# TensorE's expert loop: 16 tiles a pass instead of 8, with the expert words carried in registers

## The diff under test

TensorE's loop now holds 16 steps (two rounds of 8) and makes 7 passes in place of 14. Two registers, allocated ahead of the loop, keep one word each from pass to pass; a round needs its own word and, for its first steps, that of the round before. The word of the next round is loaded in the fourth step of a round, between the first and the second product of that step. At the head of the loop, and once behind the first load, the registers are copied to fresh ones. The matmuls, their operands, their order and their waits stay as they were, and so do the other engines.

```diff
-            def step(s, k, w1, w2):
+            def step(s, k, w1, w2, between=lambda: None):
...
                     count_slots(1)
+                between()
                 if not known or 0 <= s - 3 < NS:
                     second_product(s - 3, (k - 3) % 8, w2, first=known and s - 3 < 2)
...
             ROUNDS = NS // 8
-            with pe.Fori(PEEL // 8, ROUNDS) as i:
-                w = words_of(i - 1, 2)
-                for k in range(8):
-                    step(i * 8 + k, k, offset_of(w[(k + 7) // 8], (k - 1) % 8), offset_of(w[(k + 5) // 8], (k - 3) % 8))
+            assert (ROUNDS - PEEL // 8) % 2 == 0
+            held = [pe.alloc_register(f"word{u}") for u in range(2)]
+
+            def load_word(u, n):
+                pe.reg_load(held[u], EWD[0:1, ds(n, 1)])
+
+            load_word(0, PEEL // 8)
+            load_word(1, PEEL // 8 - 1)
+            with pe.Fori(0, (ROUNDS - PEEL // 8) // 2) as i:
+                word = [pe.snap(held[u]) for u in range(2)]
+                for u in range(2):
+                    r = i * 2 + (PEEL // 8 + u)
+                    for k in range(8):
+                        step(r * 8 + k, k, offset_of(word[u if k >= 1 else 1 - u], (k - 1) % 8), offset_of(word[u if k >= 3 else 1 - u], (k - 3) % 8),
+                             between=lambda: load_word(1 - u, r + 1) if k == 3 else None)
+                        if k == 3 and u == 0:
+                            word[1] = pe.snap(held[1])
```

## What the kernel has to compute

```python
def attention(x, W_qkv, W_out, b_out):            # x: 2 x 4096 x 256
    q, k, v = jnp.split(jnp.einsum('bnd,ed->bne', x, W_qkv), 3, axis=-1)
    q, k = jax.nn.relu(q) + EPS, jax.nn.relu(k) + EPS
    kv = jnp.einsum('bnd,bne->bde', k, v)
    z = 1.0 / (jnp.einsum('bnd,bd->bn', q, k.sum(axis=1)) + EPS)
    return jnp.einsum('bne,fe->bnf', jnp.einsum('bnd,bde,bn->bne', q, kv, z), W_out) + b_out

def experts(x, router_w, w1, w2):                 # 8 experts, hidden width 512
    top_vals, top_idx = jax.lax.top_k(jnp.einsum('btd,ed->bte', x, router_w), 2)
    top_w = jax.nn.softmax(top_vals, axis=-1)
    h = jnp.square(jax.nn.relu(jnp.einsum('nd,edh->enh', xf, w1)))
    y = jnp.einsum('enh,ehd->end', h, w2)
    y_sel = y[top_idx, token]                     # the two experts of each token
    return sum over the two of top_w * y_sel

x = layernorm(x + attention(x, ...))
x = layernorm(x + experts(x, ...))
```

## The kernel as it stood

| what | value |
|---|---|
| time, median of 3 runs | 834.01 us (830.29 to 834.39) |
| profiled execution, its own time | 831.41 us |
| span of the profiled execution | 829.7 us |
| TensorE matmul busy | 703.3 us, 85% of the span |
| VectorE busy | 600.2 us, 72% |
| GpSimd busy | 426.8 us, 51% |
| ScalarE busy | 391.4 us, 47% |
| chain of waits: L713 and L729, the two products | 22% and 21% of the span |

### Profiler output for the unedited kernel

One profiled execution on the slowest core, in us unless ns is written; L12 is line 12 of the kernel. 1 busy time (PEld: TensorE's weight loads), 2 busy tenths in 40 slices (PEclk: granted clock), 3 DMA queues, 4 the chain that ended last, 5 costly groups with the idle time before them and its releaser, 6 DMA issues.

```text
span 829.7 us, 21259 instructions
## 1 busy us (share of the span) xinstructions
PE 703.3 (85%) x7111; PEld 627.4 (76%) x7112; DVE 600.2 (72%) x1822; ACT 391.4 (47%) x679; POOL 426.8 (51%) x392
## 2 busy tenths in 40 slices
PE   5987878888779883689999999999999999999463
PEld 4876766666568762579999999999999989899242
DVE  5566575789896499689565556565889998998276
ACT  1223424533311045555555555555576767666144
POOL 0243444343317777224777777734566665666332
PEclk9999999999978998799999999999999999999688
DMA  8950000299702222322444444324344445542774
GB/s 277 362 178 1 0 1 1 68 337 336 224 1 91 103 104 97 105 78 91 149 154 141 146 136 151 137 81 131 111 139 150 144 153 157 166 130 74 253 248 158
DMA packets 92799, 115.38 MB, mean 139 GB/s; under 512 B 7874, under 2 KB 82766, under 8 KB 92752
## 3 DMA queue, kind: packets, MB, share of 16 engines
q1 hardware_dynamic: 79792, 80.95, 32.0%
q0 software_dynamic: 12960, 33.84, 11.0%
HBM read 53.65 MB, written 62.94 MB: 141 GB/s over the span
## 4 chain that ended last, share of the span: by engine, by line
PE 60%; DVE 18%; POOL 9%; issue 6%; DMA 3%; ACT 3%; SPq 0%; DVEq 0%; ACTq 0%; POOLq 0%
PE PS L713 22%; PE PS L729 21%; POOL x_slots L447 8%; PE PS L690 4%; PE PS L603 4%; PE PS L575 3%; PE PS L589 2%; PE PS L557 2%; DVE XR L1019 2%; DMA W<-y_rows 1%; DVE KS L1073 1%; DVE VAR L1111 1%; DVE XR L1033 1%; DVE X L1135 1%; PE PS L541 1%
## 5 line engine op out<-in xcount | busy, mean ns | idle before, releaser
L713 PE MATMUL PS<-Qb,W 128*128 128x128 f16 x3408 | 214.4, 220 | 11.6 <-DVE Qb L1410 7.7
L454 POOL DMA_INDIRECT y_rows<-Qb,YID x142 | 145.3, 1024 | 150.6 <-ACT Qb L904 134.3
L729 PE MATMUL PS<-W,Qb 128*128 x1704 | 209.1, 273 | 0.0
L713 PEld LDWEIGHTS PS<-Qb,W 128*128 x3408 | 195.9, 98 | 15.7 <-issue 13.2
L729 PEld LDWEIGHTS PS<-W,Qb 128*128 128x128 f16 x1704 | 160.6, 98 | 16.7 <-DVE Qb L1436 0.3
L447 POOL DMA_INDIRECT x_slots<-X,IDX x128 | 129.8, 1014 | 57.6 <-issue 38.7
L884 ACT ACTIVATE Qb<-PS 128x512 f32<-128x512 f32 x142 | 84.7, 597 | 140.9 <-PE PS L713 136.9
L1410 DVE COPY Qb<-PS 128x512 f16<-128x512 f16 x142 | 59.9, 422 | 82.7 <-PE PS L690 82.3
L1436 DVE TENSOR_TENSOR Qb<-Qb 128x512 f16<-128x512 f32 x142 | 108.3, 763 | 4.9
L890 ACT ACTIVATE Qb<-Qb 128x512 f32<-128x512 f32 x142 | 89.4, 630 | 4.5
L575 PE MATMUL PS<-WKR,XT 128*128 128x264 f32 x384 | 61.0, 317 | 20.9 <-issue 7.8
(11 more groups left out here) (199 smaller groups left out, 971.9 us busy)
## 6 DMA issues: line engine op xcount, KB each, us to landing
x_slots<-PADROW SPq DMA_DIRECT2D x2, 9230.0 KB, 48.0
Qb<-x_slots SPq DMA_DIRECT2D x71, 260.0 KB
X<-in_L_attn_x_dram SPq DMA_DIRECT2D x16, 512.0 KB, 8.3
KS<-y_rows SPq DMA_DIRECT2D x32, 256.0 KB
W<-y_rows SPq DMA_DIRECT2D x16, 512.0 KB, 5.7
W<-in_L_ffn_w_dram SPq DMA_DIRECT2D x14, 512.0 KB, 8.7
out_dram<-STG SPq DMA_DIRECT2D x8, 512.0 KB, 3.3
out_dram<-KS SPq DMA_DIRECT2D x8, 512.0 KB, 3.2
```

The costliest lines, as they stand in the source:

```text
L454: nc.gpsimd.indirect_dma_start(out=y_rows, out_offset=bass.IndirectOffsetOnAxis(ap=YID[:, j % 16, :], axis=0), in_=YS[:, v, :], in_offset= ...
L713: last = nc.tensor.matmul(PS[:, 2 + v % 4, hc * P:(hc + 1) * P], w1_block(w, c, wp, hc), XTF[:, v % 2, (2 * c + xp) * P:(2 * c + xp + 1) * P],
L729: last = nc.tensor.matmul(PS[:, 6 + v % 2, 0:D], HHL[:, v % 2, hp, c * P:(c + 1) * P], w2_block(w, c, wp), start=(n == 0), stop=(n == 3 * ...
```

## Measured

New time over old: 0.9908, so faster.

| | before | after |
|---|---|---|
| time, median of 11 runs each | 833.36 us (829.65 to 837.63) | 825.94 us (819.62 to 834.38) |
| ratio, with its 95% interval | | 0.9908 (0.9883 to 0.9933) |
| profiled execution, its span | 829.7 us | 820.8 us |
| TensorE's loop, from its first product at L713 to the one behind its exit | 410.17 to 745.67: 335.50 us | 409.03 to 736.73: 327.70 us |

The change makes the kernel 0.92% faster, 0.0092 x 833.36 = 7.7 us. The ratio leaves out one run after the change, of 834.38 us, which is over 1.5% above the fastest. The two traced executions differ by 8.9 us in span: the loop is 7.8 us shorter, what stands ahead of it 1.1 us, and what follows it takes 84.0 us before and 84.1 us after.

The account below looks back on a forecast made before the run. The prediction took TensorE to set the loop's pace, with VectorE limiting the larger gain. Between 4.9 us (jump) and 9.8 us (loads) it chose 5.5 us less: 834.0 - 5.5 = 828.5 us, between 823.5 and 835.

Parts of the forecast that it names:

- idle lumps of 0.70 us: TensorE idle ahead of the first product, once per pass of 8 tiles; read as its own sequencer at the pass head.
- waits for VectorE's copies: Late in the loop VectorE is busy 55.56 of 60 us, so part of the time won becomes waits; no size given.
- the jump back: At the head of a pass: if the jump is what costs, half the lumps go, 7 x 0.70 = 4.9 us.
- the word loads: At the head of a pass: if the loads are what costs, all lumps go, 14 x 0.70 = 9.8 us.
- likeliest case: Whole kernel: 5.5 us less, 834.0 - 5.5 = 828.5 us; chance 0.57 for faster by over 0.5%.
- 14 lumps: One 0.70 us lump for each of the loop's 14 passes, of which the change leaves 7.
- The way to a slower time: Mid-round loads and costlier jumps add 14 x 0.70 us while 7 x 0.70 go at most: 839 us; slower 0.11.
- loads that stall in the middle of a round: Each of 14 mid-round loads holds the sequencer longer than the queued matmuls cover, adding 14 x 0.70 us.
- dearer jumps of a body twice as long: The 7 remaining jumps back, with a loop body twice as long, cost twice as much.

## Review

### Why the time fell by 7.7 us, and where the prediction was off

The forecast was 828.5 us, 5.5 us less, between 823.5 and 835; the kernel after takes 825.94 us against 833.36, a ratio of 0.9908 (0.9883 to 0.9933).

**The main cause.** At the head of each pass of 8 tiles TensorE lost 0.89 us, and most of that was the load of two expert words: while its sequencer, the part that issues its instructions, loads them (0.55 us), it issues nothing else. With the loads alone moved a round ahead, between two products, and all 14 passes kept, the kernel took 827.29 us (ratio 0.9926) and the loss at a head was 0.26 us, the jump and the register copies there together. With the longer pass alone, and the loads still at each round's head, it took 830.99 us (ratio 0.9973), and rounds without any jump still lost 0.49 us. In the loop's own length the two parts give 5.8 and 2.3 us, the whole change 7.8. By the times alone the interval of the longer pass holds no change, and that of the loads alone (0.9904 to 0.9949) overlaps that of the whole change, so the split between the parts rests on the traces. The two costs measured apart, 0.26 for a jump and 0.49 for loads without one, come to 0.75 of the 0.89 us; that each alone is partly covered by work already issued is argued.

**Read rightly: the idle lumps belong to TensorE's own instruction stream.** The prediction took the idle lumps of 0.70 us, one a pass ahead of a first product (L713), for the sequencer's, whatever name they bore. At nine of the 13 jumps back the profile put them down to VectorE, at four to issue. The copy by VectorE had ended 2.2 to 3.2 us before the waiting product, and with VectorE's program untouched and only the loads moved, the lumps shrank at every pass, under either name.

**Read rightly: TensorE bounds the loop, and a part comes back.** The prediction expected that waits for VectorE's copies would take back part of the time won. Of the 9.4 us won at the heads 1.6 us were given back at other steps. About 1.2 us of it are waits for VectorE, which is busy for 56 of 60 us late in the loop: products that start 0.06 us behind the end of its copy or split lost 1.09 us before and 2.30 us after. The rest is the load at its new place, 0.67 us, less 0.3 us elsewhere.

**The step that missed: the size of the jump against the loads.** The forecast named two costs at a head: the jump back, where half of the lumps would go for 4.9 us, and the word loads, where all would go for 9.8 us. Its likeliest case, 5.5 us less, stood close to the jump's. The jump alone costs 0.26 us of 0.89, and the loads the larger part. The case of the loads was nearer: 9.4 us were won at the heads, before 1.6 came back. Both cases lie inside the stated range, so the range held whichever was true; the experiments tell them apart, the time of the whole change does not. The Trainium skill (Runtime: NRT & Kernel Launch, Instruction fetch mechanics) puts a register load at about 200 ns a register, where it speaks of the runtime's own loads ahead of a kernel. The loads of this kernel, from a table in SBUF, take longer: 0.30 us for one word and about 0.55 us for two. Ahead of the transposes they added 0.24 and 0.43 us to their step.

**A second size that was off: the lump itself.** The idle column gave 0.70 us; from the starts of successive first products a head cost 0.89 us. The recorded end of the transposes overlaps the start of the first product by some 0.2 us, and a wait hides in that overlap first. The forecast also counted 14 lumps, where the loop jumps back 13 times before and 6 times after.

**The way to a slower time did not come.** The prediction feared loads that stall in the middle of a round, and dearer jumps of a body twice as long. The first exists at another place: between the two products 14 loads cost 0.66 us together, and nothing (-0.01 us) in the kernel with the loads alone moved; ahead of the transposes they cost 3.30 us, which is what the choice of the place avoids. The second is not there: a taken jump takes the sequencer 0.22 us with 8 tiles in the body and with 16. The loss at a head is 0.37 us after the change against 0.26 with 8 tiles, but 0.19 in another kernel of 16 tiles a pass, which copies one register at the head in place of two; so the length of the body does not set it. That the register work at the head does is read from this one pair. Either way 6 heads take 2.20 us and 13 take 3.38, and the longer pass still gives 1.2 us once the loads are moved. The Trainium skill (Runtime: NRT & Kernel Launch, Instruction fetch mechanics) says that a taken branch stalls where its target is not among the instructions already fetched. No such fetch is seen here: before the change, after it and with the loads alone moved, no packet of the instruction queues moves within 3 us of a jump back.

**What the place does.** The loaded word need not be used for the load to cost. Where it was loaded in a round's first step between the products and first used one step later, the wait came right behind the load, ahead of a product that does not use the word: 0.46 us or more at each pass head, where the address arithmetic behind the load is longer too (0.9 us against 0.3). In the middle of a pass a load of 0.30 us at that place cost nothing, and loads of 1.00 to 1.07 us cost 0.53 to 0.60 us. So a load holds up what is issued behind it, and is free only where the work already issued lasts longer. In the fourth step, between the products, that margin is small: the load alone cost 0.04 us at most, and the load with a register copy of about 0.1 us behind it 0.06 to 0.13 us.

### What to carry to other kernels

When an engine that sets the pace loses the same time once a pass, test the jump and the head's register loads one at a time: here the jump alone cost 0.26 of 0.89 us and the loads alone 0.49, and a longer loop body alone gave 2.3 us in the loop but a ratio (0.9973) that its interval does not tell from 1. Put such a load in the middle of the pass, behind a long batch of queued matmuls, and check the steps by their starts, since a loss of up to 0.3 us does not show in the idle column. Look at the records of the engine's own loads and branches too, which give the length of each. Load one word if one is enough.

### What the runs showed of the hardware beyond what was expected

A word loaded from SBUF into a register of TensorE takes its sequencer 0.30 to 0.47 us, two words in one instruction 0.53 to 0.77 us, and in one execution five loads of one word took 0.97 to 1.07 us; no other instruction of the sequencer starts meanwhile. Ahead of four transposes one word added 0.24 us to its step (0.20 without the step that also waited for VectorE) and two words 0.43 us, though the words were used only four steps later. Between two products of 24 and 12 matmuls, in the fourth step of a round, one word added nothing (-0.01 us over 14), and 0.09 us in the rounds that copied the register behind it (0.63 over 7). A taken jump takes the sequencer 0.22 us with 8 or 16 tiles in the body. A product that VectorE releases starts 0.06 us behind the end of VectorE's instruction.
